# Norms, parameters, coefficients and the first recurrence steps between attention and the scan groups, in other places of the program

### What is the reference?

```python
# _L0_xattn_ref: 16 heads of 32, one key and one value head
c = jnp.concatenate([mem, kv], axis=1)          # mem and kv are both ctx_1024
attn_prob = jax.nn.softmax(jnp.einsum('bhid,bjd->bhij', qh, k) / np.sqrt(D_HEAD), axis=-1)
out = jnp.einsum('bhij,bjd->bhid', attn_prob, v)
return out.transpose(0, 2, 1, 3).reshape(B, L, D) @ w_concat
...
# _L0_attn_ref: B 16, T 64, D 512, DI 1024, H 32, N 32
proj = jnp.einsum('btd,od->bto', x, W_in)       # gate, value_raw, params
conv = dw_bias + sum((xp[:, k:k + Tlen, :] * dw_weight[:, k] for k in range(K)))
value = jax.nn.silu(conv)
dt = jnp.clip(jax.nn.softplus(params[..., 0] + dt_bias), DT_MIN, DT_MAX)
kd = K_MAX * jax.nn.sigmoid(params[..., 1])
bc = jnp.einsum('bti,oi->bto', value, W_bc).reshape(Bsz, Tlen, H, 4, N)
bc = bc / (jnp.sqrt(jnp.sum(bc * bc, axis=-1, keepdims=True)) + EPS)
def step(carry, inp):
    z, s = carry
    S = 1.0 / (1.0 + dt_t[..., None] * k_t[..., None] + (dt_t * dt_t)[..., None] * A)
    z = S[..., None] * (z - dtE * A[None, :, :, None] * s + dtE * (Bz_t[..., None] * u_t[:, :, None, :]))
    s = s + dtE * z + dtE * (Bx_t[..., None] * u_t[:, :, None, :])
    y = jnp.einsum('bhn,bhnd->bhd', Cz_t, z) + jnp.einsum('bhn,bhnd->bhd', Cx_t, s)
    return ((z, s), y)
y = (y + skip * value) * jax.nn.silu(gate)
return jnp.einsum('bti,oi->bto', y, W_out)
...
x = x + _L0_xattn_ref(_layernorm(x, axis=-1), ctx_1024, ctx_1024, L0_xattn_w_q, L0_xattn_w_kv, L0_xattn_w_concat)
x = x + _L0_attn_ref(_layernorm(x, axis=-1), ...)
x = x + _L0_ffn_ref(_layernorm(x, axis=-1), ...)
```

### What was edited?

In `CAT_AT` and the other new tables, work is given a place (batch, key tile) inside attention. Concat tiles 0 to 5 with their residuals go into batches 10 to 15, and tiles 6 and 7 between the value products. The norms of the first half go into batches 11 to 13, its parameters into batch 14, two of its coefficient spreads into batches 14 and 15, and 28 of the 64 recurrence steps into batch 15. Value products follow attention directly, with four banks. The norms of the second half follow the values and the first `bc` products, and its parameters are divided over groups 0 to 2. The remaining recurrence steps come in two parts, 18 and 18, around the last norms. The constants move from batches 11 to 15 to batches 5 to 9, buffers are laid out anew, the weight slot of a chunk follows a new rule, and the first value chunk is loaded during batch 15. The square root of the norms becomes a logarithm and an exponential on ScalarE.

```diff
@@ -62,12 +62,22 @@
 ITEMS = UNITS + 1
 EARLY = 2
 UNITS_AT = (2, 1, 1, 1, 1, 2, 2, 1, 1, 2, 0, 0, 0)
-KV_AT, Q_AT, V_AT, TURN_AT = (0, 5), 9, 12, 10
+Q_AT, V_AT, TURN_AT = 9, 12, 10
 XG = ((0, 2), (2, 4), (4, 8))
 QG = [(0, 1, 0, 4), (1, 1, 0, 4), (2, 2, 0, 2), (2, 2, 2, 2)] + [(t0, 2, m, 1) for t0 in (4, 6) for m in range(4)]
 PVB, SIDE = 2, 3
 QBANK = (2, 4)
-CONST_AT = (11, 10)
+CONST_AT = (5, 10)
+CAT_AT = ((10, 4), (10, 10), (11, 4), (12, 4), (15, 3), (15, 5))
+CATBANK = (SIDE, SIDE, SIDE, SIDE, SIDE, 4, SIDE, PVB)
+LN_AT = ((11, 10), (12, 10), (13, 4), (13, 10))
+PARAM_AT, DT_AT, DAMP_AT = (14, 0), (14, 6), (14, 7)
+PART_AT = {2: (0, 1), 3: (2, 3), 4: (4, 5), 5: (6, 7), 6: (8,), 8: (9,), 9: (10, 11)}
+SPREAD_AT = {(14, 10): (0,), (14, 11): (1, 2), (14, 12): (3,), (15, 9): (4, 5), (15, 10): (6, 7)}
+SPREADBANK = (SIDE, 4, 5, 6)
+SCALE_AT = (15, 10)
+STEPS_AT = (0, 2, 2, 2, 2, 2, 2, 2, 2, 3, 3, 3, 3)
+REST = 18
...
+        def side_free(eng, use):
+
+            if use_no[use] == 0:
+                return
+            prev = uses[use_no[use] - 1]
+            if prev[0] == "cat":
+                eng.wait_ge(s_x1, prev[1] + 1)
+            elif prev[0] == "ln":
+                eng.wait_ge(ln_sems[2][5], prev[1] + 1)
+            elif prev[0] == "param":
+                eng.wait_ge(s_pe1, 2)
+            else:
+                eng.wait_ge(s_side, side_count(use))
+
         block = es.enter_context(nc.Block())
 
 
         def chunk_at(half, n):
 
             return 2 + half * HCHUNKS + n
+
+        def slot(s):
+
+            return (s + 1) % 2 if s >= 4 else (0, 1, 0, 0)[s]
+
+        def chunk_before(n):
+
+            return {3: 2, 4: 1, 5: 3}.get(n, n - 2)
 
...
+                    for r in range(2):
+                        sp.wait_ge(s_wout[r], 32 * (NCHUNK - 2))
+                    sp.dma_start(wh[:, slot(2), :], w16[SEQ[2], 0]).then_inc(s_w16[slot(2)], 16)
+                    sp.dma_start(wl[:, slot(2), :], w16[SEQ[2], 1]).then_inc(s_w16[slot(2)], 16)
                 sp.wait_ge(s_kvp, 2 * (b - 1))
                 sp.dma_start(ctx[u], ctx_in[b]).then_inc(s_ctx[u], 16)
-            for r in range(2):
-                sp.wait_ge(s_wout[r], 32 * (NCHUNK - 2))
-            for n in range(2, len(SEQ)):
-                if n > 2:
-                    sp.wait_ge(*chunk_used(n - 2))
-                sp.dma_start(wh[:, n % 2, :], w16[SEQ[n], 0]).then_inc(s_w16[n % 2], 16)
-                sp.dma_start(wl[:, n % 2, :], w16[SEQ[n], 1]).then_inc(s_w16[n % 2], 16)
+            for n in range(3, len(SEQ)):
+                sp.wait_ge(*chunk_used(chunk_before(n)))
+                sp.dma_start(wh[:, slot(n), :], w16[SEQ[n], 0]).then_inc(s_w16[slot(n)], 16)
+                sp.dma_start(wl[:, slot(n), :], w16[SEQ[n], 1]).then_inc(s_w16[slot(n)], 16)
                 G = last_group(n - 2)
                 if G is not None:
                     sp.wait_ge(s_rcs, G + 1)
...
+            def cat(t):
+
+                if t == 0:
+                    weights_there(pe, 1)
+                if t < 4:
+                    side_free(pe, ("cat", t))
+                elif t == 4:
+                    pe.wait_ge(s_bcc, 4)
+                elif t == 6:
+                    pe.wait_ge(s_x1, 5)
+                pe.wait_ge(s_oh, 2 * t + 2)
+                pe.wait_ge(s_ol, 2 * t + 2)
+                w_hi, w_lo = (w[:, 1, :].rearrange("p (c n) -> p c n", c=DC) for w in (wh, wl))
+                k = 0
+                for a, b in ((oth, w_hi), (oth, w_lo), (otl, w_hi)):
+                    for c in range(DC):
+                        last = mm(bank(CATBANK[t]), a[:, c, t * P:(t + 1) * P], b[:, c, :], start=(k == 0), stop=(k == 3 * DC - 1))
+                        k += 1
+                last.then_inc(s_y, 1)
+
+            def ln_turn(i):
+
+                pe.wait_ge(ln_sems[2][2], i + 1)
+                side_free(pe, ("ln", i))
+                for c in range(DC):
+                    last = nc.tensor.transpose(bank(SIDE)[:, c * P:(c + 1) * P], xn_b[:, i % 2, c * P:(c + 1) * P], ident[:, :])
+                last.then_inc(ln_sems[2][3], 1)
...
+            def value_early(v):
+
+                if v == 0:
+                    pe.wait_ge(ln_sems[2][4], 4)
+                    pe.wait_ge(ln_sems[2][5], 4)
+                    pe.wait_ge(s_bcc, 8)
+                    pe.wait_ge(s_x1, 6)
+                wait(pe, s_cv, v - 3)
...
+            def spread(u, m):
+
+                if u > 0:
+                    wait(pe, s_bcc, 4 * u + m - 1)
+                elif m == 0:
+                    pe.wait_ge(s_pdr, 1)
+                    pe.wait_ge(s_dtc, 1)
+                elif m < 3:
+                    pe.wait_ge(s_itemfree, ITEMS * B - 1)
+                else:
+                    pe.wait_ge(s_itemfree, ITEMS * B)
+                if u == 1 and m == 0:
+                    pe.wait_ge(s_bcc, 4)
+                gp, j = divmod(m, 2)
+                hf, p, th = u // SUB, u // 2 % NPASS, u % 2
+                for k in range(2):
+                    c0 = (PG * p + 2 * gp + k) * P
+                    last = mm(ps[:, 6 + m % 2 if u else SPREADBANK[m], HC * k:HC * (k + 1)], (sel_1, sel_a)[j][0:96, c0:c0 + P],
+                              pd[0:96, hf, j, HC * th:HC * (th + 1)], start=True, stop=True)
+                last.then_inc(s_bc, 1)
 
             x_turn(0)
...
+                    if (b, kt) in CAT_AT:
+                        cat(CAT_AT.index((b, kt)))
+                    if (b, kt) in LN_AT:
+                        ln_turn(LN_AT.index((b, kt)))
+                    if (b, kt) == PARAM_AT:
+                        params(0)
+                    if (b, kt) == DT_AT:
+                        dt_turn(0)
+                    for use in SPREAD_AT.get((b, kt), ()):
+                        spread(use // 4, use % 4)
+
+
             for hf in range(2):
...
-                        pe.wait_ge(ln_sems[3][4], 4)
-                        pe.wait_ge(ln_sems[3][5], 4)
-                        for m in range(4):
-                            spread(0, m)
+                if hf == 0:
+                    for v in range(4):
+                        value_early(v)
+                    cat(6)
+                    cat(7)
+                    for v in range(4, VC):
+                        value_early(v)
+                    pe.wait_ge(s_cv, 6)
+                    layer_norm(3, range(2))
+                    pe.wait_ge(s_x1, 8)
...
+                        bc(0, 0)
+                        bc(0, 1)
+                        bc(0, 2)
+                        layer_norm(3, range(2, 4))
+                        bc(0, 3)
+                        values(0)
+                        ss(0)
+                        params(1)
+                        continue
                     bc(g, 0)
...
                     bc(g, 2)
                     bc(g, 3)
                     ss(g)
-                    if hf == 0 and g == 0:
...
+            for v in range(4):
+                last_tap_early(v)
+            x1_scale(6)
+            x1_scale(7)
+            for v in range(VC):
+                silu_early(v)
+                value_hi(v)
+                if v < 4:
+                    last_tap_early(v + 4)
...
+            def residual_1(t):
+
+                dve.wait_ge(s_y, t + 1)
+                V.scalar_tensor_tensor(x[:, t, :], ps[:, CATBANK[t], :], UNS, x[:, t, :], ALU.mult, ALU.add).then_inc(s_x1, 1)
+                dve.wait_ge(s_x1, t + 1)
+                link(V.bn_stats(stats[:, t, :], x[:, t, :]))
+                link(V.bn_aggr(mv[:, t, :], stats[:, t, :]))
+                V.tensor_scalar(rstd[:, t:t + 1], mv[:, t:t + 1, 1], EPS, None, ALU.add).then_inc(s_v1, 1)
...
+            def params(hf, part):
+
+                own, low = slice(32 * hf, 32 * hf + 32), slice(32 - 32 * hf, 64 - 32 * hf)
+                y, dt, r, kd = (cp[hf][own, j, :] for j in range(4))
+                pr_ = prod[hf][own, :]
+                if part == 0:
+                    dve.wait_ge(s_pe1, 2 * hf + 2)
+                    link(V.tensor_scalar(y, y, 0.11, None, ALU.min))
...
+            def advance(n):
+
+                while n:
+                    u, t = divmod(done[0], TH)
+                    m = min(n, TH - t)
+                    recur(u, t, m)
+                    done[0] += m
+                    n -= m
...
+                    for t, (cb, ck) in enumerate(CAT_AT):
+                        if 13 * b + kt == 13 * cb + ck + 1:
+                            residual_1(t)
+                    if (b, kt - 2) in LN_AT:
+                        ln_lo(LN_AT.index((b, kt - 2)))
                     if b + 1 < B:
                         for i in range(units_before(kt), units_before(kt + 1)):
                             unit_max(b + 1, i)
+                        for p in range(2):
+                            if b + 2 < B and kt == kv_at(b)[p] + 3:
+                                k_lo(b + 2, p)
                         if kt == TURN_AT - 1:
```

(176 more changed lines are left out.)

372 lines of the change are left out of this document (208 added, 164 removed).

### What did one profiled run look like?

How to read it: one execution, slowest core, us unless ns; L and a number is a source line. 1 busy time by engine, 2 the same in 40 slices (tenths; PEclk the granted TensorE clock), 3 DMA queues, 4 the chain that set the end, 5 groups by cost and what they waited for, 6 DMA issues and landing times.

```text
span 1491.6 us, 27057 instructions
## 1 busy us (share of the span) xinstructions
PE 1312.0 (88%) x11442; PEld 615.8 (41%) x11442; DVE 1000.6 (67%) x1654; ACT 609.7 (41%) x1076; POOL 225.2 (15%) x170
## 2 busy tenths in 40 slices
PE   4799999999999999935859999997989999998788
PEld 3343434434344443322324554454434455454343
DVE  7766677676767777467866688877545777546642
ACT  5255555555556564445413333332234232332220
POOL 5576445454400000000000000000000000000000
PEclk9699999999999999967878999998999999998889
DMA  7868655565522200000213433333123343332101
GB/s 261 319 244 316 249 203 202 202 220 200 199 104 89 118 2 1 2 28 29 70 44 110 111 121 93 108 113 112 63 81 121 100 121 117 97 124 90 60 15 43
DMA packets 52632, 182.62 MB, mean 122 GB/s; under 512 B 6496, under 2 KB 6880, under 8 KB 50464
## 3 DMA queue, kind: packets, MB, share of 16 engines
q1 hardware_dynamic: 50928, 178.58, 34.7%
q0 software_dynamic: 576, 2.10, 0.4%
q10 hardware_dynamic: 1008, 0.23, 0.1%
HBM read 148.37 MB, written 32.51 MB: 121 GB/s over the span
## 4 chain that ended last, share of the span: by engine, by line
PE 66%; DVE 23%; ACT 4%; DMA 3%; issue 3%; SPq 1%; DVEq 0%; ACTq 0%
PE ps L752 14%; PE ps L593 13%; PE ps L533 6%; PE ps L580 6%; PE ps L564 6%; PE ps L676 4%; PE ps L791 3%; PE ps L882 3%; DVE arena L1505 3%; DVE arena L1502 3%; DMA arena<-norm_rows 2%; DVE arena L1310 2%; PE ps L946 1%; DVE arena L1340 1%; PE ps L659 1%
## 5 line engine op out<-in xcount | busy, mean ns | idle before, releaser
L1340 DVE TENSOR_REDUCE arena<-ps 128x1 f32<-128x802 f32 x256 | 248.4, 989 | 146.0 <-PE ps L564 144.5
L1051 ACT ACTIVATE arena<-ps 128x512 f32<-128x512 f32 (+1 forms) x416 | 228.7, 596 | 162.3 <-PE ps L580 160.2
L752 PE MATMUL ps<-arena,wh 128*128 128x512 f16 x1024 | 255.1, 406 | 10.5 <-ACT arena L1137 10.5
L752 PEld LDWEIGHTS ps<-arena,wh 128*128 128x128 f16 x1024 | 104.0, 104 | 144.8 <-issue 31.8
L580 PE MATMUL ps<-arena 104*128 104x512 f16 (+1 forms) x416 | 156.7, 388 | 0.3 <-ACT arena L1051 0.3
L593 PE MATMUL ps<-arena 128*32 128x256 f32 (+1 forms) x1664 | 134.2, 394 | 3.9 <-DVE arena L1359 3.9
L564 PE MATMUL ps<-arena 96*128 96x401 f16 x512 | 133.6, 345 | 4.6 <-issue 2.9
L593 PE MATMUL ps<-arena,ones 128*32 128x256 f32 (+1 forms) x1664 | 129.3, 383 | 0.0
L752 PE MATMUL ps<-arena,wl 128*128 128x512 f16 x512 | 121.0, 379 | 0.0
L465 POOL TENSOR_TENSOR wl<-wst,wh 128x1024 f16<-128x1024 f32 x50 | 107.4, 2148 | 4.2
L533 PE MATMUL ps<-arena 128*64 128x400 f32 (+1 forms) x512 | 103.5, 551 | 1.9 <-DVE arena L1322 1.6
(11 more groups left out here) (233 smaller groups left out, 1665.7 us busy)
## 6 DMA issues: line engine op xcount, KB each, us to landing
arena<-in_ctx SPq DMA_DIRECT2D x16, 3202.0 KB, 11.8
wst<-in_w SPq DMA_DIRECT2D x52, 512.0 KB, 7.4
wh<-w SPq DMA_DIRECT2D x46, 512.0 KB, 3.6
wl<-w SPq DMA_DIRECT2D x46, 512.0 KB, 4.5
arena<-norm_rows SPq DMA_DIRECT2D x64, 256.0 KB, 4.9
w<-wh SPq DMA_DIRECT2D x48, 256.0 KB, 4.2
w<-wl SPq DMA_DIRECT2D x48, 256.0 KB, 5.2
norm_rows<-arena SPq DMA_DIRECT2D x16, 256.0 KB, 2.0
```

The source lines that it names most:

```text
L752: last = mm(bank(j), a[:, c, j % 2, :], b[:, c, :], start=(k == 0), stop=(k == 3 * VC - 1))
L1051: f(pr[k % 2][0:nk, 512 * q:512 * q + 512], ps[0:nk, n % 2, :], ACT.Exp, scale=SC).then_inc(s_exp, 1)
L1340: V.tensor_reduce(mxp[:, n // 2, n % 2:n % 2 + 1], ps[:, o:o + 2, 0:KB], AX.XY, ALU.max).then_inc(s_itemfree, 1)
```

### How fast was the old version?

| | before |
|---|---|
| median of 3 runs | 1498.29 us |
| profiled execution | 1493.38 us, span 1491.6 us |
| granted TensorE clock, mean | 0.917 |
| TensorE matmuls busy | 1312.0 us (88%) |
| VectorE busy | 1000.6 us (67%) |
| ScalarE busy | 609.7 us (41%) |

### Faster or slower?

Change in run time: +0.91%.

The changed kernel takes 1511.31 us (median of 4 runs, 1508.98 to 1512.08) against 1497.44 us of the kernel before in the same comparison. The ratio is 1.0091, with a 95% interval of 1.0067 to 1.0115. The profiled execution has a span of 1506.5 us, 14.9 us more than before, at a mean granted clock of 0.913 instead of 0.917. TensorE is busy for 1337.7 us instead of 1312.0 us with almost the same matmuls (11458 instead of 11442).

What follows compares the result with a forecast made beforehand. TensorE was taken to bound attention, and a single chain of waits the part from there to the groups. A 53 us gain, with attention's lengthening counted, less 15 us given back gave 38 us, so 1460 us, range 1438 to 1486.

Steps and rivals of the forecast that it cites:

- 38 us more in attention: In attention: with concat tiles, first-half norms, parameters and spreads moved in, it ends at about 658 instead of 620 us.
- 91 us less from attention's end to the first scaled norms: Behind attention: with work moved out and values following at once, this chain shrinks from 163 to about 72 us.
- 15 us given back in the first groups: In groups 0 to 2: the second half's parameters now stand there, an estimated 15 us of VectorE work.
- the price of attention: In attention: TensorE time for moved products, transposes and spreads plus 10 us of stalls; end at about 658, not 620.
- 28 us for products, transposes and spreads: In attention, on TensorE: 15.6 us of concat, and an estimated 12 us for four transposes, the parameter product and spreads.
- 10 us of stalls for the shared side bank: In attention: moved tiles share one bank with keys and values, and their copies delay exponentials and maxima; estimated 10 us.
- this second piece: From values to first group: only 36 recurrence steps (22 us) and second-half norms (12 us) remain, 34 us instead of 54.
- 38 by the first group product: Behind attention: values follow at once and end near 692 us, so the first group product comes 38 us earlier.
- 20 behind it: After the values: 28 of 64 recurrence steps moved into the last batch leave 34 us instead of 54.
- the other side: In attention: ten or so side-bank uses wait behind VectorE copies, 5 us each, 50 us more, 1510 us; slower: chance 0.04.

### Why was the prediction wrong?

The forecast was 1460 us, from 38 us more in attention, 91 us less from attention's end to the first scaled norms (163 to about 72), and 15 us given back in the first groups. The kernel took 1511.31 us, 0.9% slower.

**The main cause.** Work moved into attention makes TensorE wait there, and behind most of the longer waits it runs at the lower clock for a while; in batch 14 the granted clock was 0.73 on average, where it had been 0.94. Batches 5 to 15 became 89 us longer where the forecast had 38, which eats up the whole 88 us won behind attention; the first groups' 14 us then make the loss. Three pieces of work on VectorE and ScalarE cause about half of the 89 us, and 43 of the 51 us by which these batches missed the forecast: with the constants at another key tile, with 12 parameter operations left out of batch 14 and with three quarters of the norms' copies left out, the kernel took 1466.03 us (ratio 0.9789, 0.9761 to 0.9816). The two omissions are no repair, since the work has to be done somewhere, but they show that the forecast's time nearly comes out when these waits are taken away.

**The step that failed: the price of attention.** The forecast took 28 us for products, transposes and spreads, and 10 us of stalls for the shared side bank. Measured were 89.0 us: 36.6 us more idle time of TensorE and 52.4 us more busy time. The moved matmuls were busy for 27.4 us, so the products were sized right. The other 25.0 us of busy time are almost all attention's own matmuls, which took longer at the lower clock. So the term that was mis-sized is the stalls: 61.6 us instead of 10, 25 of them paid through the clock, which the forecast left out.

**A line of the change that was not in the sum: the constants.** They were moved from batches 11 to 15 to batches 5 to 9, at key tile 10. There they stand on VectorE directly ahead of the copy and split of the next query products. That split releases the side bank, and the transposes of the next values wait for the bank on TensorE: 14.9 us in five batches, 4.6 before. The same matmuls also took 6.4 us more, at a clock of 0.93 instead of 0.98. Together that is the 16.7 us by which these batches grew. Moved to key tile 4, where VectorE otherwise waits for score products (3.4 us in batch 6 of the changed kernel), the constants cost nothing that can be seen: the five batches took 177.8 us, against 179.5 before and 196.2 with the change, and the kernel took 1489.28 us, 0.5% faster than the kernel before (ratio 0.9953, 0.9934 to 0.9972). The same single number put into the kernel before made that slower by 1.2% (1.0119, 1.0076 to 1.0162). In the place that they had before, batches 11 to 15, there are no query products to split, and no such wait.

**Batch 14: the parameters.** It grew from 28.1 to 52.3 us, 7.0 us of it moved matmuls. VectorE's chain of dependent operations alternates with the row maxima that free the score banks, ScalarE's damping waits for that chain ahead of its exponentials, and the spreads wait for the last of it. The granted clock was 0.73 in this stretch. With 12 of the operations left out, 6.7 us of VectorE work, the batch took 42.6 us at a clock of 0.91, TensorE's waits for the score banks fell from 4.6 to 0.7 us, and the kernel's ratio to the one before fell from 1.0091 to 1.0026. The wait of 3.7 us ahead of the spreads stayed.

**Batches 11 to 13: the norms' copies.** They grew from 96.8 to 126.0 us. The added matmuls are 7.7 us of that. With the copies at a quarter of their width, 15.3 us went away, 8.1 as idle time and 7.2 as clock, and the kernel took 1495.09 us (ratio 0.998, 0.9958 to 1.0001). A ScalarE copy of 2.5 us stands ahead of the next exponentials, and the two VectorE splits behind it hold the side bank. Of the idle time that is left, 4.6 us are waits for the row maxima: the second half of the next keys is computed one key tile later than before, and its split on VectorE now stands directly ahead of the last maximum. That is the same pattern as with the constants, seen in the trace alone and not tested by a run.

**What was right.** From attention's end to the first scaled norms the forecast had 72 us, and 75.0 were measured: 34.6 us to the first group product where the forecast had 34, and 40.4 us from there. For this second piece the forecast's own steps give 34 us. They add up to 58 us won by the first scaled norms (38 by the first group product and 20 behind it), where the forecast wrote 53; so the good fit of the 72 us rests in part on this slip. For the second half's parameters in the groups it had 15 us; the distances between the first three scaled norms grew by 10.2 and 3.8 us.

The forecast also named the other side: side-bank waits behind VectorE copies, 5 us a use and 1510 us in all. The pattern is what happened; that the time fits so well is partly luck, since 16.7 us of the loss came from the constants, which were no use of the bank in that count, and 25 us came through the clock. It left a chance of only 0.10 to anything but a faster kernel. The page before did not speak against a loss: attention had TensorE busy 38.10 of 40 us, so a wait in its order had almost no slack to vanish into, and the clock's reaction to waits stood in the same trace, at 0.61 in the stretch from 640 to 660 us where TensorE was busy for 4.37 of 20 us.

On the clock, the Trainium skill's page "TensorE: Matmul & The Clock Gate" says in "Part 1: The HAM clock gate" that "the default state is throttled, and activity releases the throttle". The trace agrees in direction: granted clock fell where idle time grew, to 0.73 of full in batch 14 with 11.3 of 52.3 us idle, and was 1.00 again in batches 11 to 13 when idle time there was halved to 7.7 us. But the share of idle time alone does not set the clock: with the 12 operations left out, batch 14 was idle for 9.2 of 42.6 us, the same 22%, and had 0.91. What went away there was the longest wait for a score bank (3.4 us, and 0.7 after).

**What stays open.** With the three edits batches 5 to 15 are still 46 us longer than before, 30 us in busy time, of which 27 us are the moved matmuls, and 16 us in idle time. The waits that are left, for the row maxima in batches 10 to 13 and those of batches 14 and 15, were not taken apart by a run. How much of the 88 us could be kept without leaving work out was not tried beyond the constants. The lengths of batches come from one profiled execution of each kernel: batches 5 to 9, which were alike in the changed kernel and in the two runs that only left work out of later batches, took 196.2, 200.0 and 199.3 us in them, so a few us of such a length are no finding.

### What carries over to other kernels?

Before work is moved under an engine that is busy all the time, look at what stands in order behind it on the helping engines: operations of one to two microseconds ahead of the copy that hands on a shared bank were paid in full by the busy engine (10.3 us of added waits in five batches), and again through its clock (6.4 us). Price moved work as its matmuls, plus every copy that stands ahead of a hand-over, plus the lower clock behind each wait. And read every number of a diff, also those that only seem to make room: here one table entry was worth 1.4%.

### What did the runs show of the hardware?

The copy of the query split (32x1024, float16, VectorE L1505) took 0.42 us in one batch and 1.26 us in another. The long ones start while GpSimd works on a weight piece and end 0.27 to 0.28 us after that GpSimd operation does. The timeline of the changed kernel around the copy in batch 6 (start, us, engine, line):

```profile
333.29 1.36 POOL L527 TENSOR_SCALAR wh<-wst 128x1024 f16<-128x1024 f32 x1 [20.54 <-DMA wst<-in_w]
333.66 1.26 DVE L1505 COPY arena<-arena 32x1024 f16<-32x1024 f16 x1
```

GpSimd ends at 334.65 us and the copy at 334.92. With the constants ahead of it, four of five such copies fell into a GpSimd operation (1.15 to 1.26 us each); with the constants at key tile 4, one of five did (0.77 us). So the five copies took 5.3 us where they took 2.6 us in the kernel before: the place of the constants added about 0.5 us a batch to the wait in this way, beside their own 1.2 to 2.1 us. The Trainium skill's "GPSIMD Engine Reference", section "1. Specifications", has the SBUF interfaces as shared with VectorE, with contention for some VectorE instructions; the trace agrees for this copy, and no run here tells which property of the copy makes it so.

The cost of the clock was not expected either: in batch 14 the same 297 matmuls were busy for 40.99 us at 0.73 and for 33.47 us at 0.91.
